# A ring of matrix blocks: the rest after rounding is kept in the block's own slot

## What was changed

The tensor `a_low` is no longer one of four halves: it is laid over the ring at the same address, with the ring's shape and the type fp32r. VectorE writes the rest over the part of the block that it was taken from, and TensorE reads it there. The slot of a split block is free once TensorE has multiplied its second half (`s_split`), and `plan` puts the end of the block's use at the end of its time on TensorE. The ring has eleven slots. `a_high` keeps its four halves.

```diff
-SLOTS = 9
+SLOTS = 11
...
             b.last_use = ("split", 2 * n_split)
             loads.append((b, clock))
+            clock += SPLIT_US
             ends[id(b)] = clock
-            clock += SPLIT_US
             return
...
+        ring_at = -(-nc.sbuf_base // 32) * 32
         a_ring = sb("a_ring", [P, SLOTS, tiles * wide])
+        a_low = nc.alloc_sbuf_tensor_at("a_low", [P, SLOTS, tiles * wide], F32R, offset=ring_at)
         a_high = sb("a_high", [P, HALVES, half * wide], F32R)
-        a_low = sb("a_low", [P, HALVES, half * wide], F32R)
...
             kind, count = b.last_use
-            return {"split": s_low, "plain": s_plain, "again": s_again, "x": s_x_turned}[kind], count
+            return {"split": s_split, "plain": s_plain, "again": s_again, "x": s_x_turned}[kind], count
...
-                        nc.tensor.matmul(acc[:, place, :], rounded, a_low[:, n % HALVES, part],
+                        nc.tensor.matmul(acc[:, place, :], rounded, a_low[:, b.slot, t * wide:(t + 1) * wide],
...
-                nc.vector.tensor_tensor(a_low[:, n % HALVES, :], a_ring[:, b.slot, part], a_high[:, n % HALVES, :],
+                nc.vector.tensor_tensor(a_low[:, b.slot, part], a_ring[:, b.slot, part], a_high[:, n % HALVES, :],
                                         ALU.subtract).then_inc(s_low, 1)
```

## What the kernel has to compute

```python
def _L0_gnn_ref(x, L_tilde, weights, bias):      # K = 3
    T_prev = x
    out = T_prev @ weights[0]
    T_curr = L_tilde @ x
    out = out + T_curr @ weights[1]
    for k in range(2, K + 1):
        T_next = 2.0 * (L_tilde @ T_curr) - T_prev
        out = out + T_next @ weights[k]
        T_prev, T_curr = (T_curr, T_next)
    return out + bias

def _L1_gnn_ref(t, x, A):
    Ax = A @ x
    outer = 0.01 * jnp.sum(x * Ax, axis=1, keepdims=True)
    return 1.0 - 0.1 * x - outer

x = _layernorm(x + _L0_gnn_ref(x, adj, L0_gnn_weights, L0_gnn_bias), axis=-1)
x = _layernorm(x + _L1_gnn_ref(L1_gnn_t, x, adj), axis=-1)
```

## The kernel as it stood

| | |
|---|---|
| median of 3 executions | 1697.8 us (1694.49 to 1698.28) |
| the profiled execution, its own time | 1695.84 us |
| its span in the profile | 1694.0 us |
| PE busy | 1634.2 us (96%) |
| DVE busy | 1069.9 us (63%), 870.9 of them the subtraction into `a_low` |
| ACT busy | 837.7 us (49%), 744.3 of them the rounding into `a_high` |
| HBM read | 664.96 MB, 394 GB/s over the span |
| one load of a block | 1024 KB, median 11.5 us from issue to landing |

### Profiler output for the unedited kernel

The page is one execution under the profiler, slowest core; times in us unless marked ns, Lnnn a source line. Parts: engine busy times, 40 slices in busy tenths (PEclk is TensorE's granted clock), DMA queues, the critical chain, the costliest instruction groups (busy, mean ns, idle before and its releaser), DMA issues.

```text
span 1694.0 us, 18657 instructions
## 1 busy us (share of the span) xinstructions
PE 1634.2 (96%) x7386; PEld 1040.8 (61%) x7386; DVE 1069.9 (63%) x1140; ACT 837.7 (49%) x907; POOL 112.6 (7%) x133
## 2 busy tenths in 40 slices
PE   7999999999999999899999999999999999999985
PEld 4444445556667777688888886556566665577332
DVE  1122334455677888788889887766666675667155
ACT  1112223344566677677777774544445554466010
POOL 0100000001111110000000000200100000000000
PEclk9999999999999999999999999999999999999999
DMA  9999999999999999799999996899999999999996
GB/s 383 387 422 421 421 422 421 422 421 421 421 421 418 407 358 374 308 352 375 373 379 373 373 386 281 362 390 409 404 421 421 421 422 422 420 422 421 421 422 265
DMA packets 93862, 668.28 MB, mean 394 GB/s; under 512 B 10448, under 2 KB 12624, under 8 KB 12624
## 3 DMA queue, kind: packets, MB, share of 16 engines
q1 hardware_dynamic: 91296, 664.84, 96.3%
q10 hardware_dynamic: 2480, 2.26, 0.4%
HBM read 664.96 MB, written 2.10 MB: 394 GB/s over the span
## 4 chain that ended last, share of the span: by engine, by line
PE 86%; DMA 9%; DVE 3%; ACT 1%; issue 1%; DVEq 0%; SPq 0%; ACTq 0%
PE acc L695 19%; PE acc L699 18%; PE acc L697 18%; PE acc L707 13%; DMA a_ring<-a_blocks 9%; PE spare L720 6%; PE side L707 3%; PE side L720 3%; PE spare L812 2%; DVE a_low L887 2%; PE turned L769 1%; PE turned L720 1%; ACT a_high L517 1%; PE turned L797 1%; DMA w_all<-weights 0%
## 5 line engine op out<-in xcount | busy, mean ns | idle before, releaser
L887 DVE TENSOR_TENSOR a_low<-a_ring,a_high 128x1024 fp32r<-128x1024 f32 x718 | 870.9, 1246 | 262.5 <-ACT a_high L517 246.9
L517 ACT ACTIVATE a_high<-a_ring 128x1024 fp32r<-128x1024 f32 x718 | 744.3, 1057 | 367.0 <-PE acc L699 196.5
L695 PE MATMUL acc<-a_high,operand 128*128 128x512 f32 x1436 | 573.1, 399 | 15.5 <-DVE a_low L887 13.3
L699 PE MATMUL acc<-a_high,operand 128*128 128x512 f32 x1436 | 560.9, 391 | 0.0
L697 PE MATMUL acc<-a_low,operand 128*128 128x512 f32 x1436 | 560.8, 391 | 0.0
L695 PEld LDWEIGHTS acc<-a_high,operand 128*128 128x128 f32 x1436 | 270.3, 188 | 108.8 <-DVE a_low L887 39.4
L707 PE MATMUL acc<-a_ring,raw 128*64 128x512 f32 x656 | 306.8, 601 | 0.6 <-DMA a_ring<-a_blocks 0.6
L707 PE MATMUL side<-a_ring,raw 128*64 128x512 f32 x656 | 306.8, 602 | 0.0
L699 PEld LDWEIGHTS acc<-a_high,operand 128*128 128x128 f32 x1436 | 270.1, 188 | 58.4
L697 PEld LDWEIGHTS acc<-a_low,operand 128*128 128x128 f32 x1436 | 270.6, 188 | 52.8
L707 PEld LDWEIGHTS acc<-a_ring,raw 128*64 128x64 f32 x656 | 83.1, 137 | 137.8 <-issue 130.9
(11 more groups left out here) (77 smaller groups left out, 642.2 us busy)
## 6 DMA issues: line engine op xcount, KB each, us to landing
a_ring<-a_blocks SPq DMA_DIRECT2D x632, 1024.0 KB, 11.5
a_ring<-x_halves SPq DMA_DIRECT2D x2, 1024.0 KB, 10.8
out<-total ACTq DMA_DIRECT2D x8, 256.0 KB, 9.5
w_all<-weights ACTq DMA_DIRECT2D x2, 64.0 KB, 6.6
bias_all<-bias ACTq DMA_DIRECT2D x1, 32.0 KB, 10.7
```

What stands on the lines that cost most here:

```text
L517: act.activation(a_high[:, n % HALVES, :], a_ring[:, b.slot, part], ACT.Copy).then_inc(s_high, 1)
L695: nc.tensor.matmul(acc[:, place, :], rounded, a_high[:, n % HALVES, part], start=first and t == 0, stop=False, skip_group_check=True)
L699: last = nc.tensor.matmul(acc[:, place, :], rest, a_high[:, n % HALVES, part], start=False, stop=False, skip_group_check=True)
L887: nc.vector.tensor_tensor(a_low[:, n % HALVES, :], a_ring[:, b.slot, part], a_high[:, n % HALVES, :], ALU.subtract).then_inc(s_low, 1)
```

## On the chip

Run time stayed within half a per cent, down by 0.42%.

The changed kernel takes 1690.97 us (median of 7 executions, 1688.81 to 1692.11) against 1697.83 us before (7 executions, 1694.49 to 1700.94). The ratio is 0.9958 with a 95% interval of 0.9946 to 0.9969, or 7.1 us less (5.3 to 9.2). The profiled execution after took 1691.2 us, with a span of 1689.4 us.

What follows compares the result with a forecast made beforehand. The prediction took the last full ring, before DMA runs gapless from 1200 us, as bound: two slots gain 5.4 us less 2.9 among split blocks, or 3.58 at pairs; expected 3.3 us less, 1694.5 us, range 1689.5 to 1698.5.

Steps and rivals of the forecast that it cites:

- the likeliest single class given (within 0.2%): Whole kernel: time within 0.2% of before, chance 0.47, against 0.43 for faster and 0.10 for slower by over 0.2%.
- The end is set by the last moment at which a full ring held a load back: Last full ring, before 1200 us: everything still to load then follows at the DMA's rate; moving that moment gives 3.3 us less.
- The loads up to 400 us were already limited by DMA, so nothing else moves: Loads up to 400 us: already at the DMA's limit, so no gain or loss outside the last full ring.
- The later release: Split blocks' slots: freed when TensorE is done, near 631.2 us, not VectorE at 628.29 us; 2.9 us later.
- the forecast's mix: Last full ring: net 2.5 us earlier among split blocks, 3.58 us where a pair is awaited, mixed places up to 5 us.
- The way to the other side: Before the pairs: VectorE's slots held through several pairs block later loads, bank one block smaller, about 1700.5 us; no own chance.

## Afterwards

### Why the prediction was right in direction and forecast half the gain

The prediction was 1694.5 us, in a range of 1689.5 to 1698.5, so 3.3 us less; measured were 1690.97 us and 7.1 us less by the ratio. The time lies in the range, the gain is twice as large, and the likeliest single class given (within 0.2%) was not what came: the kernel is 0.42% faster. That the time lies in the range is owed to the range's width: the sum had one of the two gains and nothing for the other.

**The main cause.** The DMA runs without gaps from some 80 to 540 us and from some 1190 us to the end; in front of each of these stretches it stands idle because every slot of the ring is taken. Between them TensorE sets the pace. Two more slots let the DMA go into both stretches with more blocks moved, and each lead comes out at the end. With the two slots for the first 200 of 634 loads alone the kernel took 1694.93 us (2.7 us less than before), with them from load 200 on alone 1693.67 us (4.6 us less), with both 1690.97 us. With them only for loads 200 to 399, the TensorE-limited middle, it took 1698.11 us, as before (1697.84). Against the changed kernel with nine slots (1698.41 us) these shares are 3.5 us for loads 0 to 199, 0.3 for loads 200 to 399 and 3.4 from load 400 on, and 7.4 for all.

**"The end is set by the last moment at which a full ring held a load back": right in part.** For the end part it held, and its size too. The forecast for it was 3.3 us; the slots from load 200 on brought 4.6 us (2.7 to 6.3), those from load 400 on 2.9 (1.4 to 4.2). Two blocks at 421 GB/s would be 4.98 us. What the step left out is that another full ring, 1100 us earlier, also sets the end.

**"The loads up to 400 us were already limited by DMA, so nothing else moves": this step failed.** It put at nothing a term that measured 2.7 us (1.2 to 4.4), or 3.5 us against the kernel with nine slots. It took a stretch without gaps for a stretch without gains and did not look for the gap ahead of it. In the first row of blocks TensorE also multiplies x by the weights, 1.16 us of matmuls for each block, so that a block takes it 2.95 us (timeline of TensorE before, start and duration):

```profile
50.64 1.16 PE L812 MATMUL spare<-w_x,a_ring 64*128 64x128 f32 x8
53.59 1.16 PE L812 MATMUL spare<-w_x,a_ring 64*128 64x128 f32 x8
```

That is slower than the 2.49 us of a load, so the ring of nine filled, and near 65 us the DMA idled: share 0.85 from 60 to 70 us, 1.01 with eleven slots. The DMA-limited rows behind it then came 3.56 us earlier (the end of a row at 544.62 instead of 548.18 us), and since TensorE limits the next part, it began and ended earlier by what was left of that. This is a second gain that adds to the one at the end, not one that the other hides: the 3.3 us that were forecast and this one (2.7 to 3.5) make 6.0 to 6.8, near the 7.1 measured.

**The later release: a full 2.9 us is ruled out, the forecast's mix is not.** The prediction charged 2.9 us (VectorE's rest ready at 628.29 us, TensorE's use ended near 631.2 us) where the ring is full among split blocks, nothing where the wait is for a pair, and forecast a value between. With nine slots and the release by TensorE the kernel took 1.0 us more than before (0.5 less to 2.5 more), so the full 2.9 us is ruled out and a part of it, as in the forecast, is not. Near the last gap SyncE, before it can issue a load, waits for both kinds. Waits of SyncE from 1180 to 1200 us, before (us in total, times, longest):

```profile
SPq L499 <- DVE a_low L887: 10.8, 2, 6.3
SPq L499 <- PE spare L720: 6.6, 1, 6.6
SPq L499 <- PE side L720: 2.0, 1, 2.0
```

The first line is for split blocks, the other two are for pairs. Which of these waits decides was not tried by itself.

**The way to the other side** (slots that are held through the pairs and hold back the loads behind them, 1700.5 us) did not come: the changed kernel is 7.1 us faster, and even with nine slots its median is only 0.6 us above the kernel before, its ratio 1.0 us. The assignment of slots in another order, tried alone in the kernel before, took 1697.82 us against 1697.80.

**What was not kept of the lead.** At 1600 us the kernel after was 2.82 MB or 6.7 us ahead, at the end of the profile 4.6 us (spans of 1689.4 and 1694.0 us). The medians lie further apart, as the profiled execution of the kernel before (1695.84 us) was 2.0 us quicker than its median and that of the kernel after (1691.2 us) was not. Busy time by stretch near the end (the last three figures are TensorE's granted clock, the DMA share and GB/s), before:

```profile
1660.00:1680.00 20.00, 13.30 (x62) 4.53 (x60) 12.11 (x23) 1.20 (x3) 0.00 (x0) 1.00 0.91 374
```

and after:

```profile
1660.00:1680.00 20.00, 14.57 (x68) 5.32 (x64) 6.95 (x14) 1.78 (x4) 0.00 (x0) 1.00 0.57 232
```

The last load and the work behind it in the chain of waits, before and then after (start, duration, what):

```profile
1661.24 18.05 DMA a_ring<-a_blocks
...
1679.43 3.67 PE acc L720 x16
```

```profile
1651.40 23.25 DMA a_ring<-a_blocks
...
1674.79 3.67 PE acc L722 x16
```

The last load now waits 23.25 us in the queue instead of 18.05, and it lands 4.6 us earlier, not 6.7: the final loads end in a trickle. The depth of the ring alone does not explain it: the kernel with eleven slots only for loads 0 to 199 ended with nine and had a share of 0.58 from 1672 to 1676 us and 0.23 in the 4 us behind, against 0.96 and 0.53 before. Why was not tried.

### What to carry to other kernels

When a kernel alternates between the DMA and an engine as its limit, go through every DMA-limited stretch and look for the idle DMA *ahead* of it; each can be a gain of its own for a deeper ring, and here the gains of two stretches added. An idle DMA in a stretch that TensorE limits counts only as the bank of loaded blocks that stands when it ends. A buffer that holds a derived copy can be turned into depth of the ring by writing over the source: here two slots bought with it were worth 7.1 us, and holding each slot longer cost at most 2.5 us.

The Trainium skill, page "Perfetto Trace Analysis", section "Identifying Performance Opportunities", names a gap that repeats on the engine that should be saturated as a possible sign of too little on-chip buffer. Here too little buffer was the cause, but the gap did not repeat: a single one of a few us (share 0.85 in 10 us) was worth 2.7 us.

### What the runs showed of the hardware

TensorE's clock differed from one profile to the next at the same place. After the first sweep TensorE waits 0.81 us for ScalarE and then 2.01 us for VectorE in both kernels; behind that it ran at 2.4 GHz before, and at 1.2 GHz for some 3 us after. Busy time by stretch (the last three figures are TensorE's granted clock, the DMA share and GB/s), before:

```profile
688.00:692.00 4.00, 1.37 (x7) 1.09 (x8) 2.33 (x6) 2.24 (x4) 0.00 (x0) 1.00 1.02 403
```

and after:

```profile
688.00:692.00 4.00, 4.00 (x12) 3.16 (x13) 2.51 (x3) 2.11 (x3) 0.00 (x0) 0.61 0.30 127
```

The granted clock of 0.61 is a mean over a stretch of which a part ran at 1.2 GHz; there matmuls started 0.43 us apart, and 0.23 us at 2.4 GHz. In the profiled execution of the changed kernel this cost 1.6 us, the lead falling from 3.49 to 1.89 us. All eight kernels profiled have the wait of 2.01 us, and three had the slow stretch near it: the changed one, the one with nine slots (0.57 from 694 to 698 us) and the one with the slots from load 400 on (0.60 and 0.55 from 690 to 698 us). The Trainium skill, page "TensorE: Matmul & The Clock Gate", section "Part 1: The HAM clock gate (the "warmup" mystery)", says that the window in which activity is looked at is free-running, so that the same kernel meets it differently from run to run. The executions of one kernel here differ too, though none of these runs shows the reason. In 31 executions of the kernel before, the mean granted clock lay between 0.992 and 0.997; the eleven at 0.997 took 1696.4 us on average, the five at 0.992 and 0.993 took 1700.4. The seven executions of the changed kernel lay between 0.995 and 0.997, and its three at 0.997 took 1690.3 us on average. So at the same clock the gain is 6.1 us by executions of two different series, and about 1 us of the 7.1 may be the clock's.

The DMA held 421 GB/s over hundreds of us with loads of 1 MB, and the same rate with eleven slots as with nine (421 and 422 GB/s from 1220 to 1240 us). The Trainium skill, page "DMA: Bandwidth & Descriptors", section "Bandwidth", has 425 GB/s for 16 MB in one transfer; the loads queued behind each other come near it with 421.
